# Attention maxima without a mask row: masked context rows replaced by copies at load, and the first score pair always issued behind the shift

## The diff under test

Masked rows are taken out of the maxima at load. VectorE computes from the mask, for each context row, the row to read: the row itself if it is unmasked, else the first unmasked row of its batch. TensorE turns this table and GpSimd loads the context with it by indirect transfers, one a batch, four a quad. As a copy of an unmasked row cannot raise the maximum, the mask row, its two tables and its transfers go, and the score tiles shrink from 64 rows to 32: `by_query` u = 0 uses rows 0 to 63, u = 1 rows 64 to 127. The transfers that spread a quad's queries and keys go from eleven to five. The first score pair of a step stands before `turn_back` for all four b. On VectorE the first maximum now comes before the residual addition for all b in the loop. The prologue is reordered: x and queries come before the context and keys, the mask is the first load, GpSimd issues the indirect loads ahead of its `deviations` (the power that gives rstd). The masked keys still get their bias in the exponential. On ScalarE and VectorE the prologue's copies follow the new order. Declarations, these reorderings and waits that only change their names are left out below.

```diff
-        early_query = (1, 2)
-        first_tasks = ((CT, 0, ps_p[:]), (KP, 0, k_bank[1]), (XT, 0, k_bank[0]), (QP, 0, k_bank[3]),
-                       (VP, 0, k_bank[2]), (CT, 1, k_bank[0]), (XT, 1, k_bank[1]), (KP, 1, ps_p[:]))
-
-        by_vector = ((XT, 0), (CT, 1), (XT, 1))
+        first_tasks = ((XT, 0, k_bank[0]), (QP, 0, k_bank[3]), (CT, 0, ps_p[:]), (KP, 0, k_bank[1]),
+                       (VP, 0, k_bank[2]), (XT, 1, k_bank[1]), (CT, 1, k_bank[0]))
+
+        by_vector = ((XT, 0), (XT, 1), (CT, 1))
...
-        def spread_pairs(eng, par):
-            for u in range(PAIRS):
-                eng.dma_start(q_pairs[par][0::2, u, :].bitcast(F32), q_all[64 * u:64 * u + 64, :]) \
-                    .then_inc(first_ok[par], 16)
+        def spread_queries(eng, par):
+            eng.dma_start(q_rows[par][:].bitcast(F32), q_all[:]).then_inc(rows_ok[par], 16)
+
+        def spread_keys(eng, par, blocks=range(R)):
+            for n in blocks:
+                eng.dma_start(k_blocks[par][n::R, n, :].bitcast(F32), k_all[par][n::R, :]).then_inc(rows_ok[par], 16)
...
-            def load_context(q, par):
-                sp.dma_start(context_in[:, par], context[bass.ds(q * NB, NB)].rearrange("b k d -> k b d")) \
-                    .then_inc(ld_ctx[par], 16)
-
+            sp.dma_start(mask_rows[:], mask).then_inc(ld_masks, 16)
...
-            sp.dma_start(mask_rows[:], mask).then_inc(ld_masks, 16)
-            load_context(1, 1)
-
-
-            def spread_keys(q, par, u):
-                sp.wait_ge(k_ok, q + 1)
-                for n in range(R):
-                    sp.dma_start(k_pairs[par][2 * n::2 * R, u, n, :].bitcast(F32),
-                                 k_all[par][64 * u + n:64 * u + 64:R, :]).then_inc((first_ok, rest_ok)[u][par], 16)
-
-            def spread_mask(q, par):
-                sp.dma_start(k_pairs[par][1::64].bitcast(F32).rearrange("p u n c -> p (u n) c"),
-                             masked_rows[:, bass.ds(q, 1), :].to_broadcast([2, PAIRS * R, NB * KV])) \
-                    .then_inc(first_ok[par], 16)
-
-            sp.wait_ge(masked_ok, 1)
-            for n in range(2):
-                sp.dma_start(masked_rows[n:n + 1], masked[:]).then_inc(maskrow_ok, 16)
...
+            sp.wait_ge(pad_ok[0], 2)
             sp.wait_ge(q_ok, 1)
-            spread_diag(sp, 0, (3,))
+            spread_diag(sp, 0, (0, 1))
+            sp.wait_ge(k_ok, 1)
+            spread_keys(sp, 0, (0, 1))
+            spread_diag(sp, 0, (2,))
...
-                if ahead >= 3:
-                    sp.wait_ge(ct_ps, q + 2)
-                    load_context(q + 3, 1 - par)
                 if ahead >= 2:
                     sp.wait_ge(q_ok, q + 3)
-                    spread_pairs(sp, par)
-                    spread_keys(q + 2, par, 0)
-                    spread_mask(q + 2, par)
-                    spread_keys(q + 2, par, 1)
+                    spread_queries(sp, par)
+                    sp.wait_ge(k_ok, q + 3)
+                    spread_keys(sp, par)
                     spread_diag(sp, par)
...
+            def gather_context(par, sources):
+                for b in range(NB):
+                    pool.indirect_dma_start(context_in[:, par, b, :], None, context.rearrange("b k d -> (b k) d"),
+                                            bass.IndirectOffsetOnAxis(ap=sources[:, b:b + 1], axis=0)) \
+                        .then_inc(ld_ctx[par], 16)
+
+            def sources_of(q, par):
+                pool.wait_ge(ct_ps, q - 1)
+                pool.tensor_copy(source_quad[par][:], source_rows[:, bass.ds(q * NB, NB)]).then_inc(squad_ok, 1)
+
 
             pool.wait_ge(power_ok, 3)
+            pool.wait_ge(source_ok, 1)
+            gather_context(0, source_rows[:, 0:NB])
             deviations(0)
+            pool.memset(ones[:], 1.0).then_inc(ones_ok, 1)
             pool.wait_ge(xn_ok, NB)
             pad_keys(0)
+            gather_context(1, source_rows[:, NB:2 * NB])
             deviations(1)
...
             def step(k, par, ahead):
                 q = 2 * k + par
+                if ahead >= 3:
+                    sources_of(q + 3, 1 - par)
                 if ahead:
                     pool.wait_ge(exp_ok, PAIRS * NB * q + EXP0)
+                    if ahead >= 3:
+                        pool.wait_ge(squad_ok, q + 1)
                     exp_biases(q + 1, 1 - par)
                 if ahead < 2:
                     roots(1 - ahead)
                 if ahead >= 3:
+                    gather_context(1 - par, source_quad[1 - par])
                     deviations(q + 3)
                     add_bias(q + 3)
...
+            pe.transpose(ps_o[0:KV, B:2 * B], source_rows_f[:], ident[0:B, 0:B]).then_inc(source_ps, 1)
 
             def turn_raw(n):
                 pe.wait_ge(ld_w[n], 16)
...
                         mm = pe.transpose(bank[:, b * S:(b + 1) * S], xn[:, b, :], ident[:])
                     mm.then_inc(xt_ps, 1)
                 elif task == CT:
-                    pe.wait_ge(ld_ctx[par], 16 * (k + 1))
...
             def by_query(b, par, u, banks=ps_q[:]):
 
                 for s in range(2):
-                    rows = slice(64 * s, 64 * s + 64)
-                    mm = pe.matmul(banks[:, s * 512:s * 512 + R * KV], q_pairs[par][rows, u, b * S:(b + 1) * S],
-                                   k_pairs[par][rows, u, :, b * KV:(b + 1) * KV], start=True, stop=True)
+                    rows = slice(32 * (2 * u + s), 32 * (2 * u + s) + 32)
+                    mm = pe.matmul(banks[:, s * 512:s * 512 + R * KV], q_rows[par][rows, b * S:(b + 1) * S],
+                                   k_blocks[par][rows, :, b * KV:(b + 1) * KV], start=True, stop=True)
                 mm.then_inc(s_ps, 1)
 
...
             for task, q, bank in first_tasks:
 
-                if (task, q) == (KP, 0):
-                    pe.wait_ge(ld_qk_bias, 32)
-                    pe.wait_ge(ident_d_ok, 1)
-                    pe.matmul(k_bank[3][:, 0:2], ident_d[:], qk_bias_raw[:], start=True, stop=True).then_inc(bias_ps, 1)
-                    pe.wait_ge(wt_ok, 1)
-                elif (task, q) == (XT, 0):
+                if (task, q) == (XT, 0):
                     pe.wait_ge(wt_ok, 2)
                 elif (task, q) == (QP, 0):
                     pe.wait_ge(bias_ok, 1)
                     warm_up(2)
+                elif (task, q) == (KP, 0):
+                    pe.wait_ge(source_ok, 1)
+                    pe.transpose(ps_o[0:KV, 0:B], is_masked[:], ident[0:B, 0:B]).then_inc(maskt_ps, 1)
+                    warm_up(3)
                 elif (task, q) == (VP, 0):
                     pe.wait_ge(wt_ok, 3)
                 elif (task, q) == (XT, 1):
-                    pe.wait_ge(maskf_ok, 1)
-                    pe.transpose(ps_o[0:KV, 0:B], mask_rows_f[:], ident[0:B, 0:B]).then_inc(maskt_ps, 1)
                     pe.wait_ge(k_ok, 1)
-                    warm_up(2)
                 prepare(task, q, 0, q, bank)
...
...
                         shift()
                     if more[2]:
                         pe.wait_ge(max_ok, PAIRS * (t + 3))
-                    if more[3] and b in early_query:
+                    if more[3]:
                         if b == 1:
-                            first_of_quad(pars[3], k + par + 1)
+                            rows_of_quad(pars[3], k + par + 1)
                         by_query((b + 3) % NB, pars[3], 0)
                     if last_tasks and b == 3:
                         pe.wait_ge(o_ok, t + 1)
...
                         pe.wait_ge(ylo_ok, 1)
                         turn_y(1)
                         up(0, 0)
-                    if more[3] and b not in early_query:
-                        if b == 1:
-                            first_of_quad(pars[3], k + par + 1)
-                        by_query((b + 3) % NB, pars[3], 0)
                     if ahead == 0 and b == 2:
                         warm_up(4)
                     pe.wait_ge(att_ok, t + 1)
...
...
             dve.memset(var2[:], 0.0)
             for n in range(2):
                 dve.memset(neg_max[n][:], 0.0).then_inc(maxzero_ok, 1)
-            dve.memset(q_diag[0][:], 0.0).then_inc(pad_ok[0], 1)
-            dve.memset(q_pairs[0][:].bitcast(F32), 1.0).then_inc(pad_ok[0], 1)
+
+            dve.wait_ge(number_ok, 1)
+            dve.tensor_copy(row_number_f[:], row_number[:]).then_inc(numberf_ok, 1)
+            dve.wait_ge(ld_masks, 16)
+            dve.tensor_scalar(is_masked[:], mask_rows[:], 0.0, None, ALU.is_equal).then_inc(ismasked_ok, 1)
+            dve.wait_ge(numberf_ok, 1)
+            dve.wait_ge(ismasked_ok, 1)
+            dve.scalar_tensor_tensor(out=candidates[:], in0=is_masked[:], scalar=NO_ROW, in1=row_number_f[:],
+                                     op0=ALU.mult, op1=ALU.add).then_inc(candidates_ok, 1)
+            dve.wait_ge(candidates_ok, 1)
+            dve.tensor_reduce(first_row[:], candidates[:], AX.X, ALU.min).then_inc(firstrow_ok, 1)
```

(92 more changed lines are left out.)

51 lines of the change are left out of this document (11 added, 40 removed).

## The program it belongs to

```python
def attention(query, ctx, mask):          # query = layernorm(x)
    Q = (query @ Wq.T + bq).reshape(B, 128, 16, 8).transpose(0, 2, 1, 3)
    K = (ctx @ Wk.T + bk).reshape(B, 120, 16, 8).transpose(0, 2, 1, 3)
    V = (ctx @ Wv.T + bv).reshape(B, 120, 16, 8).transpose(0, 2, 1, 3)
    scores = jnp.einsum('bhqd,bhkd->bhqk', Q, K) / sqrt(8)
    scores = jnp.where(mask == 0, -jnp.inf, scores)
    out = jnp.einsum('bhqk,bhkd->bhqd', softmax(scores, axis=-1), V)
    return out.transpose(0, 2, 1, 3).reshape(B, 128, 128)

x = x + tanh(g_xattn[0]) * attention(layernorm(x), ctx_1024, mask)
x = x + tanh(g_ffn[0]) * ffn(layernorm(x), w_up, w_down)
```

## Where the time went without the edit

| | us |
|---|---|
| time, median of 3 (lowest to highest) | 229.11 (228.86 to 229.41) |
| the profiled execution's own time | 229.33 |
| its span in the profile | 227.5 |
| TensorE busy (matmul) | 214.7 (94%) |
| VectorE busy | 175.9 (77%) |
| ScalarE busy | 150.5 (66%) |
| GpSimd busy | 54.7 (24%) |
| TensorE busy in 58 to 76 us (four attention steps, about) | 17.62 of 18.00 |
| VectorE, ScalarE, GpSimd busy there | 14.62, 13.03, 2.41 |
| granted TensorE clock, all of the span | 1.00 |

### One profiled run, no edit

One profiled execution on the slowest core, in us unless ns is written; L12 is line 12 of the kernel. 1 busy time (PEld: TensorE's weight loads), 2 busy tenths in 40 slices (PEclk: granted clock), 3 DMA queues, 4 the chain that ended last, 5 costly groups with the idle time before them and its releaser, 6 DMA issues.

```text
span 227.5 us, 7124 instructions
## 1 busy us (share of the span) xinstructions
PE 214.7 (94%) x2778; PEld 152.8 (67%) x2778; DVE 175.9 (77%) x466; ACT 150.5 (66%) x252; POOL 54.7 (24%) x64
## 2 busy tenths in 40 slices
PE   7999999999999999999999998888889999999994
PEld 7775655665665575566566564555578899999994
DVE  7687787878787877878787867887885887778572
ACT  5424776687667776668757765576699857866640
POOL 7469501201020120120120000096120422012232
PEclk9999999999999999999999999999999999999999
DMA  6545262123115023212211211000000011111013
GB/s 154 133 123 150 85 196 55 44 94 95 37 62 135 23 72 92 54 62 66 49 52 49 46 33 67 0 4 3 0 3 0 3 46 49 46 46 48 3 48 92
DMA packets 19377, 13.77 MB, mean 61 GB/s; under 512 B 2944, under 2 KB 17176, under 8 KB 19352
## 3 DMA queue, kind: packets, MB, share of 16 engines
q1 hardware_dynamic: 18616, 12.77, 19.7%
q10 hardware_dynamic: 736, 0.66, 1.2%
HBM read 4.88 MB, written 2.10 MB: 31 GB/s over the span
## 4 chain that ended last, share of the span: by engine, by line
PE 82%; DVE 13%; issue 4%; POOL 0%; DVEq 0%; ACT 0%; POOLq 0%
PE ps_o L696 13%; PE ps_q L896 11%; PE ps_k L675 10%; PE ps_q L667 10%; DVE neg_max L952 6%; PE ps_o L703 4%; PE ps_q L624 4%; PE ps_k L790 3%; PE ps_k L791 3%; PE ps_o L881 3%; PE ps_p L659 3%; PE ps_p L654 3%; PE ps_p L651 2%; PE ps_k L688 2%; PE ps_p L647 2%
## 5 line engine op out<-in xcount | busy, mean ns | idle before, releaser
L562 ACT ACTIVATE probs<-ps_k,exp_bias_quad 120x1024 f32<-120x1024 f32 x64 | 68.5, 1111 | 36.5 <-PE ps_k L688 36.5
L952 DVE TENSOR_REDUCE neg_max<-ps_q 128x8 bf16<-128x960 f32 x62 | 71.5, 1153 | 18.1 <-PE ps_q L667 17.6
L696 PE MATMUL ps_o<-probs,v_blocks 120*32 120x128 f32 x1024 | 34.6, 276 | 4.1 <-DVE att L964 4.1
L696 PEld LDWEIGHTS ps_o<-probs,v_blocks 120*32 120x32 f32 x1024 | 26.0, 109 | 18.0 <-DVE att L964 16.8
L675 PE MATMUL ps_k<-q_diag,k_all 32*120 32x512 f32 x256 | 36.3, 636 | 0.0
L667 PE MATMUL ps_q<-k_rows,q_pairs 64*128 64x480 f32 x124 | 29.9, 478 | 1.5 <-DVE neg_max L952 1.3
L896 PE MATMUL ps_q<-wd_t,act_h 128*128 128x128 f32 x224 | 27.9, 278 | 0.0
L896 PEld LDWEIGHTS ps_q<-wd_t,act_h 128*128 128x128 f32 x224 | 26.2, 192 | 0.1
L688 PEld LDWEIGHTS ps_k<-max_rows,row_of 4*120 4x120 bf16 x512 | 13.1, 128 | 16.4 <-issue 12.9
L597 ACT ACTIVATE act_h<-ps_k 128x512 f32<-128x512 f32 x32 | 16.5, 605 | 9.9 <-PE ps_k L791 9.9
L393 POOL TENSOR_TENSOR rstd<-var_eps,minus_half 128x4 f32<-128x4 f32 x8 | 8.2, 1027 | 53.2 <-DVE var_eps L941 53.2
(11 more groups left out here) (144 smaller groups left out, 330.8 us busy)
## 6 DMA issues: line engine op xcount, KB each, us to landing
xs<-in_x SPq DMA_DIRECT2D x8, 256.0 KB, 3.4
context_in<-in_ctx SPq DMA_DIRECT2D x8, 240.0 KB, 3.7
k_rows<-k_all SPq DMA_DIRECT2D x64, 30.0 KB, 1.9
q_diag<-q_all SPq DMA_DIRECT2D x29, 64.0 KB, 1.9
q_pairs<-q_all SPq DMA_DIRECT2D x14, 128.0 KB
out<-xs SPq DMA_DIRECT2D x7, 256.0 KB, 2.3
q_pairs<-q_all ACTq DMA_DIRECT2D x2, 128.0 KB
wu_raw<-in_L_ffn_w_up SPq DMA_DIRECT2D x1, 256.0 KB, 3.2
```

What stands on the lines that cost most here:

```text
L562: act.activation(probs[b % 2][:, 2 * u:2 * u + 2].rearrange("p r n s -> p (r n s)"), ps_k[0:KV, u * 1024:(u + 1) * 1024], ACT.Exp, bias=ex ...
L696: mm = pe.matmul(ps_o[32 * j:32 * j + 32, u * S:(u + 1) * S], v_blocks[par][:, b, h, :], probs[b % 2][:, h // R, h % R, :], start=(a == 0) ...
L952: dve.tensor_reduce(neg_max[b % 2][:, 2 * u:2 * u + 2, 0:R], banks.rearrange("p (r c) -> p r c", r=2)[:, :, 0:R * KV] .rearrange("p r (n k ...
```

## Measured

The edit cost 7.9% of the run time.

| | before | after |
|---|---|---|
| time, median (lowest to highest), us | 229.22 (228.86 to 229.41) | 247.09 (246.23 to 248.43) |
| span of the profiled execution, us | 227.5 | 245.3 |
| first rstd starts | 5.94 | 11.61 |
| first score pair starts | 16.46 | 25.05 |
| first query projection inside the loop (b = 1) starts | 31.98 | 47.00 |

The kernel became slower by 17.9 us; the ratio is 1.0787, with a 95% interval of 1.0736 to 1.0837. The table says where: 15.0 us are lost before the second step of the attention loop (47.00 - 31.98), 3.3 us more in the next five quads (143.05 - 47.00 = 96.05 against 124.78 - 31.98 = 92.80), and a little is given back at the end (the spans differ by 17.8 us). Of the 15.0 us, 8.6 are lost up to the first score pair (25.05 against 16.46) and 6.4 between it and the second step.

The account below looks back on a forecast made before the run. The prediction took the attention steps as bound by TensorE (98% busy), gated once per step by VectorE's reduction. It summed 229.1 + 4.7 (attention steps) + 1.5 (prologue) = 235.3, taken as 235.0 us, range 229.5 to 239.5.

Parts of the forecast that it names:

- 4.7 us lost in the attention steps: Attention steps: turn_back behind the first score pair at b=0 and b=3 delays products, about 0.65 us a quad.
- the prologue's 1.5 us: Prologue: first scores, at 16.46 us before, come 0 to 4 us later behind two quads of loads, say 1.5.
- a gate: Attention steps: VectorE's reduction of maxima must end before TensorE overwrites score banks; overlapping by-key scores only lengthens that wait.
- The price of a load: Prologue: each indirect load on GpSimd assumed to take about as long as the 1.03 us rstd operation.
- rstd's 3 us: Prologue: rstd, ready before at 6.97 us, stands behind four indirect loads on GpSimd and comes about 3 us later.
- Strongest the other way: Cheap loads, first scores 2 us earlier, VectorE's lead keeps products on time: 227.0 us; chance of faster 0.20.

## Afterwards

### Why the prediction was wrong

The forecast was 235.0 us, with 4.7 us lost in the attention steps and 1.5 in the prologue; measured were 247.09. That the kernel gets slower was right, and so was the loss in the steps, but for its size. The step that failed is the prologue's 1.5 us: at the first query projection inside the loop the changed kernel was 15.0 us late.

The main cause of the loss is the loading of the context by indirect transfers issued on GpSimd, in a prologue in which everything waits for that engine: with plain loads in their place, and all else of the change kept (the masked rows then stay in the maxima), the kernel took 238.62 us instead of 247.09. That is 8.4 us of the 17.9; at the first query projection in the loop it is 9.65 of the 15.0. The other 9.5 were taken apart by runs that add one part of the change at a time, each compared with the kernel before on the same chip:

| what of the change is in | us over before | the part's own | first query projection in the loop starts (31.98 before) |
|---|---|---|---|
| first score pair before turn_back for all b | 3.2 | 3.2 | 32.09 |
| and 32-row tiles without mask row | 4.1 | 0.9 | 32.81 |
| and the prologue's new order (queries ahead of keys) | 7.0 | 2.9 | 35.63 |
| and the table of source rows | 9.5 | 2.5 | 37.35 |
| and the indirect loads, which is all of it | 17.9 | 8.4 | 47.00 |

By their intervals the totals are known to within 0.6 to 1.2 us, so the 0.9 is hardly more than noise, and the 2.9 and 2.5 are rough. The last column tells the parts apart more sharply, as it stands ahead of a late fall of the clock: with the table in and plain loads, the clock was granted at 0.68 and 0.75 from 143 to 149 us, and a stretch that takes 37.0 us in the profiles of the row above and of the row below took 38.6. So the totals put too much on the table and too little on the loads; by the last column the table costs 1.7 us and the loads 9.65. A part's own price holds on top of the parts above it; no run adds the indirect loads to the old prologue.

- **TensorE is bound by a gate, the next score pair waiting for VectorE's reduction, so the rows that the 32-row tiles leave free win nothing.** Right. In the changed kernel the scores by key start beside the second score pair (58.83 and 58.82 us), and the next pair still starts 1.73 us behind it; before it was 1.74. A quad takes 19.2 us with the new order alone and 19.2 with the tiles added.
- **With turn_back behind the first score pair at b = 0 and 3, products start 0.35 and 0.3 us later, 0.65 us a quad, 4.7 in all.** The mechanism and the size of a quad are right: products waited 0.34 us more for att (the divided result of the batch before) at b = 3, and 0.24 us at b = 0 where they had not waited, and the kernel before with this order alone lost 0.66 us a quad over five quads. The sum was too high: the whole kernel lost 3.2 us, not 4.7 (seven quads and one more b = 0 at these prices make 4.85). After the fifth quad no further loss shows (3.4 us behind there, 3.0 at the feed-forward part's first transposes). The prediction counted seven quads alike, and the last ones are not: they prepare no further quad, and were not priced.
- **The loads delay rstd by about 3 us and the first scores by 0 to 4, say 1.5; nothing else is put down for the prologue.** This is the step that failed. The first scores came 8.6 us late, and 6.4 us more were lost between them and the first query projection in the loop, where the prediction had no term. With plain loads the first scores came 4.3 us earlier, and the stretch behind them was 5.35 us shorter (16.60 us against 21.95). Four things were missed.
  - *The price of a load.* It was assumed at 1.03 us, by another operation of GpSimd; four of these are 4.1 us, and how they became 3 was not said. A load holds GpSimd for 0.98 us and the next starts 1.29 us after it began, so that four held the queue for 5.1 us (6.53 to 11.61). rstd came 5.7 us late instead of 3; 4.3 us of this go with the loads, as with plain loads it started at 7.27, and about 1 us with the table. The Trainium skill, "DMA: Bandwidth & Descriptors", Specifications, gives about 1 us as the first-byte latency of a transfer issued from GpSimd; that is another quantity than the engine's time, of which the trace has 0.98 us for a load of 120 rows, and 0.30 us more between two.
  - *No slack on either side.* Of rstd's 3 us the prediction let half reach the first scores, without a row that would take up the rest. Nothing did: with the loads gone rstd and the first scores both came 4.3 us earlier. Nor did another order on GpSimd help. With rstd moved ahead of the loads, x was turned 3.9 us earlier, but TensorE then waited 3.12 us for the first context and 1.03 for the second, its clock was granted at 0.50 from 12 to 21 us instead of 12 to 18, and the first scores came 0.7 us later; the time was 246.48 us.
  - *The order of the prologue.* Listed in the diff and not priced: with the keys behind the queries on TensorE and ScalarE, and without indirect loads or table, the first scores came at 19.03 us instead of 16.46. The seven steps of the table, which were named, but given no time, cost 1.7 us up to the loop and 2.5 in the total.
  - *What a late GpSimd meets, and TensorE's clock.* The fills and additions that GpSimd had done before VectorE normalised the third quad now fell on that moment, and the four operations took 4.26 us instead of 1.13. With the third quad's loads put behind those fills and additions they took 1.11 us again. The Trainium skill, "SBUF — State Buffer", Who interferes with whom, says that an operation of VectorE in its two-port modes, which one of this kind can be, and one of GpSimd exclude each other from a shared pair of ports, the first to issue blocking the other; the trace agrees for VectorE (4.26 us beside fill and additions, 1.10 with nothing beside them), while GpSimd was hardly held (its fill took 1.82 us and its two additions 2.59, against 1.80 and 2.50 before). After both gaps in TensorE's work the clock was granted at 0.50: none of its instructions ran from 9 to 12 us, and from 12 to 18 the query projection took 2.08 us instead of 1.13; 0.92 us of work stood between 36 and 40, and from 40 to 45 the products took 1.94 instead of 1.08. With plain loads it stayed at 1.00 in the same stretches, and the normalising took 1.10 us: both effects went with the loads, and are part of the 8.4 us.
- **Strongest the other way: cheap loads, first scores 2 us earlier, 227.0 us.** Nothing of it was seen. Five transfers instead of eleven did not bring the first scores forward even with the old prologue and plain loads (16.96 us against 16.19).

What stays open: how the loads' cost behind the first scores divides between the queue, the meeting of the two engines and the clock. Moving the third quad's loads removed the meeting, and 3.5 us at that point, but TensorE then waited 2.60 us for the third context, its clock was granted at 0.66 from 40 to 45 us, and the executions of 244.93, 245.49 and 248.46 us cannot be told from the changed kernel's 246.23 to 248.43.

### What to carry to other kernels

A transfer that moves to a compute engine's queue takes that engine's time, and what stands ready behind it in the queue waits for all of it: price the queue in the prologue first, where nothing covers it, and in the loop only then (here the loop's loads cost nothing, five quads taking 96.05 us with them and 96.06 without; the prologue's cost 8.4 us). An operation put ahead of another on an in-order engine is free only if other work stands between that other operation and what waits for its result; turn_back lost this cover at two steps of four, and each lost some 0.3 us. When a late engine's work slides, look at what it slides onto: fills and additions that were harmless ahead of VectorE's normalising operations cost 3.1 us beside them, and after both gaps on TensorE here its next work ran at the lower clock, at nearly twice the time.

### What the runs showed of the hardware

- An indirect load of 120 rows of 512 bytes holds GpSimd for 0.98 us, and in a row of them one starts every 1.29 us (all 32 of the changed kernel took between 0.98 and 1.19 us). One took 1.83 us: with rstd ahead of the loads, the first load ran beside a 1.76 us fill and the normalising operations on VectorE.
- The rows are not there when the last load leaves GpSimd. With rstd ahead of the loads that was at 14.07 us, and TensorE, which waited for the context, could turn it at 16.67; with the third quad's loads later it was at 37.72 and 41.24.
- Normalising operations on VectorE (128x128, f32) beside a fill and additions on GpSimd took 1.28 to 1.78 us each in place of some 0.3; beside indirect loads on GpSimd the four took 1.11 us, as alone.
- With the same instructions up to there, TensorE's twelve filler matmuls behind the transposes of the weights took 1.58 us in one kernel and 2.62 us in another (the changed kernel, and the one with the third quad's loads later), while the granted clock of 6 to 9 us reads 1.00 in both. What sets the moment at which the early matmuls become fast was not looked into.
